# Four neighbouring tokens in one partition: 2 KB rows in transfers, every fourth column in TensorE operands

**Trace summary.** The page is one execution under the profiler, slowest core; times in us unless marked ns, Lnnn a source line. Parts: engine busy times, 40 slices in busy tenths (PEclk is TensorE's granted clock), DMA queues, the critical chain, the costliest instruction groups (busy, mean ns, idle before and its releaser), DMA issues.

```text
span 512.7 us, 6327 instructions
## 1 busy us (share of the span) xinstructions
PE 436.2 (85%) x2100; PEld 252.6 (49%) x2100; DVE 391.2 (76%) x756; ACT 271.4 (53%) x450; POOL 288.7 (56%) x205
## 2 busy tenths in 40 slices
PE   0848578776786989999999999999999999998890
PEld 0524234342476453745465475456547547555560
DVE  7676488489897899879959978987995995854317
ACT  3568583472311538455753745656385385337352
POOL 3982095134748828375565837638566674645530
PEclk9969879799998899999999999999999999999996
DMA  8301947100036383292376449328536642334258
GB/s 219 107 0 31 226 134 164 42 1 0 21 101 170 98 197 69 61 238 61 75 162 170 74 98 224 45 82 193 124 81 159 173 85 51 96 67 78 20 101 248
DMA packets 46784, 55.70 MB, mean 109 GB/s; under 512 B 4832, under 2 KB 39072, under 8 KB 45728
## 3 DMA queue, kind: packets, MB, share of 16 engines
q1 hardware_dynamic: 35488, 46.38, 34.6%
q0 software_dynamic: 11264, 8.92, 11.8%
HBM read 42.44 MB, written 12.85 MB: 108 GB/s over the span
## 4 chain that ended last, share of the span: by engine, by line
PE 50%; DVE 26%; ACT 8%; DMA 6%; issue 6%; POOL 2%; SPq 1%; POOLq 0%; DVEq 0%; ACTq 0%
PE pY L1451 8%; PE pG L1439 6%; PE pU L1440 5%; PE pR L1258 5%; DVE state L600 5%; PE pR L1327 4%; DVE rs L609 3%; ACT tmp L1127 3%; PE pR L1319 3%; DVE mix L592 3%; DMA state<-v_dram 3%; PE pO L1284 2%; DVE state L625 2%; PE pG L1338 2%; PE pU L1339 2%
## 5 line engine op out<-in xcount | busy, mean ns | idle before, releaser
L495 POOL DMA_INDIRECT moe_sum<-y,idx x64 | 115.0, 1797 | 94.3 <-DVE y L806 77.6
L600 DVE TENSOR_TENSOR_SCAN state<-dec,state 128x512 f32<-128x512 f32 x64 | 91.1, 1423 | 1.2 <-POOL state L471 1.2
L1109 ACT ACTIVATE second<-pG,ex_bias 128x512 f32<-128x512 f32 x64 | 44.2, 690 | 69.4 <-PE pU L1440 69.2
L797 DVE SCALAR_TENSOR_TENSOR second<-pU,ex_bias,second 128x512 f32<-128x512 f32 x64 | 47.3, 738 | 32.6 <-PE pY L1451 23.1
L1451 PEld LDWEIGHTS pY<-second 128*128 128x128 f32 x496 | 57.4, 192 | 13.3 <-issue 7.2
L1451 PE MATMUL pY<-second 128*128 128x128 f32 x496 | 58.6, 276 | 3.6 <-DVE second L797 2.0
L609 DVE TENSOR_TENSOR rs<-r,state 128x512 f32<-128x512 f32 x64 | 45.6, 713 | 5.1 <-PE pO L1284 4.8
L483 POOL DMA_INDIRECT tmp<-row_table,idx x32 | 38.8, 1212 | 16.1 <-issue 8.9
L483 POOL DMA_INDIRECT second<-row_table,idx x32 | 36.6, 1144 | 9.3 <-issue 8.9
L507 POOL TENSOR_TENSOR gl<-second 128x512 f32<-128x512 f32 x12 | 18.4, 1534 | 35.4 <-ACT second L1092 31.6
L1258 PE MATMUL pR<-mix,w_rkvg 128*128 128x512 f32 x64 | 35.1, 648 | 0.0
(11 more groups left out here) (212 smaller groups left out, 849.3 us busy)
## 6 DMA issues: line engine op xcount, KB each, us to landing
state<-v_dram SPq DMA_DIRECT2D x8, 2048.0 KB
second<-in_ex_gu SPq DMA_DIRECT2D x16, 512.0 KB, 5.1
second<-in_ex_dn SPq DMA_DIRECT2D x16, 256.0 KB, 2.6
row_table<-xa SPq DMA_DIRECT2D x8, 288.0 KB, 9.4
state<-in_x SPq DMA_DIRECT2D x4, 512.0 KB, 5.7
v_dram<-v_sb SPq DMA_DIRECT2D x8, 256.0 KB
moe_sum<-y SPq DMA_DIRECT2D x8, 256.0 KB, 2.4
xa<-in_x SPq DMA_DIRECT2D x8, 256.0 KB, 13.8
```

The lines of the kernel that those rows point to most:

```text
L495: G.indirect_dma_start(moe_sum[:, :], bass.IndirectOffsetOnAxis(ap=idx[:, e * NB + q:e * NB + q + 1], axis=0), y[:, e % 2, q, :], None, co ...
L600: V.tensor_tensor_scan(kvS[:, i, 1:SEG + 1], dec[c % 2], kvS[:, i, 1:SEG + 1], kvS[:, i, 0:1], ALU.mult, ALU.add).then_inc(scan_done, 1)
L797: V.scalar_tensor_tensor(hid[:, f, :], pU[f % 2][:, :], ex_bias[:, 1, e * NF + f:e * NF + f + 1], sg[:, f % 2, :], ALU.add, ALU.mult).then ...
L1109: A.activation(sg[:, f % 2, :], pG[f % 2][:, :], ACT.Silu, bias=ex_bias[:, 0, e * NF + f:e * NF + f + 1]).then_inc(sg_ready, 1)
```

**Timings so far.**

| | before |
|---|---|
| median of 3 runs | 513.89 us (509.94 to 515.15) |
| the profiled execution's own time | 514.51 us |
| span of its trace | 512.7 us |
| mean granted TensorE clock | 0.956 of full speed |
| PE busy (matmul) | 436.2 us, 85% |
| PEld busy (weight load, overlaps PE) | 252.6 us, 49% |
| DVE busy | 391.2 us, 76% |
| ACT / POOL busy | 271.4 us, 53% / 288.7 us, 56% |
| chain that ended last, by engine | PE 50%, DVE 26%, ACT 8%, DMA 6%, issue 6%, POOL 2% |
| packets of DMA | 46784, of them 39072 under 2 KB; 55.70 MB |

**Reference program.**

```python
xn = layernorm(x)                                        # B, T, D = 2, 2048, 128
# branch s
h = rms_norm(xn, ln1_w); xx = shift(h) - h
r, k, v = (h + xx*mu_r) @ Wr, (h + xx*mu_k) @ Wk, (h + xx*mu_v) @ Wv
g = silu((h + xx*mu_g) @ Wg); w = w0 + tanh((h + xx*mu_w) @ wA) @ wB
decay = exp(-exp(w))
def step(S, inps):                                       # scan over the 2048 tokens
    kv = kt[..., :, None] * vt[..., None, :]
    o = einsum('bhk,bhkv->bhv', rt, S + u[None, :, :, None] * kv)
    return dt[..., None] * S + kv, o
s = xn + (group_norm(o) * g) @ Wo
s = s + gelu(rms_norm(s, ln2_w) @ ffn_w1) @ ffn_w2       # width 512
# branch m
scores = sigmoid(xn @ gate_w.T)
topk_score, topk_ids = top_k(scores.T, 512)              # per expert
eo = down(silu(gate(xn[topk_ids])) * up(xn[topk_ids])) * topk_score   # with biases, width 512
m = zeros.at[topk_ids].add(eo) + shared_expert(xn)       # width 256
return x + s * silu(m)
```

**Change tried.** The four tokens `4p` to `4p + 3` of a segment now lie in partition `p`, so that block `b` holds the tokens `4p + b`. Transfers of x, of the table, of `moe_sum` and of the output then have 2 KB (the table 2304 B) in one run per partition and segment in place of four runs of 512 B (576 B). Feature-major tiles keep the tokens in their order: turns into them write every fourth column of the bank, and stationary operands cut from them take every fourth column. The constants that give each place in the list its token number follow. The diff:

```diff
+        def every4(ap, b):
+
+            return ap.rearrange("p (q b) -> p b q", b=NB)[:, b]
...
                     sp.dma_start(xa[:, c * NB:c * NB + NB, 0:D], d["x"][c * SEG:c * SEG + SEG, :]
-                                 .rearrange("(b p) c -> p b c", p=P)).then_inc(x_again, 16)
-
-                xv = d["x"].rearrange("(q i p) c -> q p i c", p=P, q=4)
+                                 .rearrange("(p b) c -> p b c", b=NB)).then_inc(x_again, 16)
+
+                xv = d["x"].rearrange("(q s p b) c -> q p s (b c)", p=P, q=4, b=NB)
                 for q in range(4):
-                    sp.dma_start(x_in[:, QT * q:QT * q + QT, :], xv[q]).then_inc(x_loaded[q], 16)
+                    sp.dma_start(x_in[:, QT * q:QT * q + QT, :].rearrange("p (s b) c -> p s (b c)", b=NB),
+                                 xv[q]).then_inc(x_loaded[q], 16)
...
-                rv = rows[:, :].rearrange("(q i p) c -> q p i c", p=P, q=NSEG)
+                rv = rows[:, :].rearrange("(q p i) c -> q p i c", p=P, q=NSEG)
...
-                    sp.dma_start(moe_sum[c * SEG:(c + 1) * SEG, :].rearrange("(b p) c -> p b c", p=P),
+                    sp.dma_start(moe_sum[c * SEG:(c + 1) * SEG, :].rearrange("(p b) c -> p b c", b=NB),
...
-                view = lambda t: t.rearrange("(s b p) c -> s p b c", p=P, b=NB)
+                view = lambda t: t.rearrange("(s p b) c -> s p b c", p=P, b=NB)
...
-                        ins = X.matmul(pR[BANK["WO"]][:, b * P:(b + 1) * P], og[:, b * P:(b + 1) * P], w_o[:, :],
+                        ins = X.matmul(pR[BANK["WO"]][:, b * P:(b + 1) * P], every4(og, b), w_o[:, :],
...
-                        ins = X.transpose(pR[BANK["H2"]][:, b * P:(b + 1) * P], h2s[c][:, b, :], ident[:, :])
+                        ins = X.transpose(every4(pR[BANK["H2"]][:, :], b), h2s[c][:, b, :], ident[:, :])
...
-                            ins = X.matmul(pR[FO_BANK[c]][:, b * P:(b + 1) * P], gls[c][f][:, b * P:(b + 1) * P],
+                            ins = X.matmul(pR[FO_BANK[c]][:, b * P:(b + 1) * P], every4(gls[c][f], b),
...
-                            ins = X.matmul(pY[:, b * P:(b + 1) * P], shared_hid(n, f)[:, b * P:(b + 1) * P],
+                            ins = X.matmul(pY[:, b * P:(b + 1) * P], every4(shared_hid(n, f), b),
...
-                                X.matmul(bank[:, b * P:(b + 1) * P], shared_hid(c, f)[:, b * P:(b + 1) * P],
+                                X.matmul(bank[:, b * P:(b + 1) * P], every4(shared_hid(c, f), b),
...
-                        ins = X.matmul(bank[:, b * P:(b + 1) * P], selscore[:, b * P:(b + 1) * P], down_b[:, c, :],
+                        ins = X.matmul(bank[:, b * P:(b + 1) * P], every4(selscore[:, :], b), down_b[:, c, :],
...
-                        ins = X.transpose(pR[0][:, b * P:(b + 1) * P], gt[:, b * P:(b + 1) * P], ident[:, :])
+                        ins = X.transpose(pR[0][:, b * P:(b + 1) * P], every4(gt, b), ident[:, :])
...
-                        ins = X.transpose(pG[1][:, b * P:(b + 1) * P], score[:, b * P:(b + 1) * P], ident[:, :])
+                        ins = X.transpose(pG[1][:, b * P:(b + 1) * P], every4(score, b), ident[:, :])
...
-                        ins = X.transpose(pG[s % 2][:, b * P:(b + 1) * P], xa[:, NB * s + b, 0:D], ident[:, :])
+                        ins = X.transpose(every4(pG[s % 2][:, :], b), xa[:, NB * s + b, 0:D], ident[:, :])
...
-                        ins = X.transpose((pO, pU[0])[s % 2][:, b * P:(b + 1) * P], hrow[:, NB * s + b, :], ident[:, :])
+                        ins = X.transpose(every4((pO, pU[0])[s % 2][:, :], b), hrow[:, NB * s + b, :], ident[:, :])
...
-    base = np.repeat((seg * SEG + blk * P).ravel(), E)
-    c["tokval"] = (base[None, :] + k[:, None] - TOK // 2).astype(np.float16)
+    base = np.repeat((seg * SEG + blk).ravel(), E)
+    c["tokval"] = (base[None, :] + NB * k[:, None] - TOK // 2).astype(np.float16)
```

**After the run.** The kernel now needs 8.9% more time.

| | before | after |
|---|---|---|
| median | 514.52 us (509.94 to 516.29) | 560.67 us (558.5 to 563.21) |
| ratio, 95% interval | | 1.0892 (1.0842 to 1.0943) |
| span of the profiled execution | 512.7 us | 556.7 us |
| mean granted TensorE clock | 0.956 | 0.965 |
| PE busy / PEld busy | 436.2 / 252.6 us | 490.8 / 312.6 us |

The kernel became 9% slower, at a granted clock that is no lower, with a third fewer packets for the same 55.70 MB.

A forecast was written before the change was run, and what follows sets the result against it. It took TensorE to bound most of the chain from 200 to 470 us. From 514 us, transfers gave -2, operand loads nothing exposed and strided transpose writes +1: about 513 us, 80% range 507 to 540.

The forecast's parts named there:

- that the load would stay hidden: Dense FFN's down projection: 128 strided columns would load in some 72 ns, below the 112 of a pass; no exposed cost.
- the other side: The whole kernel becoming slower by over 1%, given a chance of 0.35.
- the strongest way to a slower time: 40 passes in each of eight segments: strided loads at half pace, 0.112 to about 0.21 us, 32 us more, 546 us.
- The transfers: Larger transfers at start and end, with table, sums and reloads having slack: together about -2 us.
- Landing of the first quarter of x: Kernel start, 3.79 us on the chain: a quarter of the descriptors may take 0.6 us off.
- the first piece of `moe_sum`: Kernel end, landing 3.1 us after issue: a faster load moves only the beginning of VectorE's work, by about 0.6 us.
- the later quarters: Rest of x at the start: they give nothing, as VectorE computes the statistics at its own pace.
- Writing every fourth column of a bank: Transposes with strided writes, without precedent in the rows read: allowed 1 us.

**Why the prediction was wrong.**

**The main cause.** In the projections that cost the time, a stationary operand that takes every fourth fp32 column loads more slowly than its pass otherwise runs, and so sets the pace. In the dense FFN's down projection the load went from 192 to 328 ns, and 32 passes from 3.57 to 7.34 us, 0.112 to 0.229 each. These passes lie on the chain. With the stride put into that projection alone, and every transfer left as before, the kernel took 544.01 us against 515.61 in the runs of before beside it; with all changed transfers kept and the operands packed, 514.08 us. The loss belongs to the operands; no loss from the transfers shows.

**The step that failed: that the load would stay hidden.** The prediction took 32 strided loads of 32 columns in 0.57 us, 18 ns each, assumed that they went through one port, and scaled this to 72 ns for 128 columns, below the 112 of a pass. Measured, a pass of 128 strided columns takes 0.229 us, or 1.79 ns a column. At that pace, as an estimate, a 32-column load lasts 1.79 x 32 = 57 ns, so loads 18 ns apart would overlap about threefold. The matmuls behind them go to four column groups in turn, so the spacing between such loads need not be the pace of one load. No run changed the groups; the overlap is worked out and not tested. The Trainium skill, page TensorE: Matmul & The Clock Gate, section Step-by-step: what each phase is for, describes separate read interfaces for the column groups of 32 and says that column tiling in four uses more of them. The trace agrees, as far as 18 against 57 ns tells. The duration had pointed the right way: 154 ns for 32 strided columns against 110 for packed ones, a row that the prediction read and then argued away. Nor did the rows show room to hide in: in the kernel before, the 224 packed loads of the FFN's projection are busy for 26.0 us, 0.116 each, beside 0.112 for a pass.

**The price of the other side was too small as well.** The prediction named the right mechanism as the strongest way to a slower time, at 320 passes x 0.1 = 32 us and 546 us. It counted only the dense FFN and the output projection. The shared expert and the bias sums ahead of the loop have 192 more strided passes (64 + 64 + 64); 512 x (0.229 - 0.112) = 60 us. The median rose by 560.67 - 514.52 = 46 us. Part of what is missing went into waits that were there already. The chain reaches the loop's first projection 15.1 us later, although 192 x 0.117 = 22.5 us would have been added by then: before, the chain had held a copy of v through memory, 13.39 us long at 175.71 us, and after the change that copy no longer lies on it. Of the shared expert's passes, 16 ran at a lower granted clock, where the stride cost them 0.34 us in all. In the first phases of the loop the period grows by 3.77 us, just the FFN's part; the eight passes of the output projection, 0.9 us more, are hidden there. At the end three more FFN projections start, 3 x 3.77 = 11.3 us, and the span grows by 9.05.

**Why two works and four does not.** With a stride of two in the dense FFN's down projection alone, the load took 197 ns, the 32 passes 3.76 us, and the kernel's time did not change (1.000, 0.9949 to 1.0051). The Trainium skill, page Advanced Engine Details and Errata, section Memory Cachelines, says that SBUF has lines of 16 bytes and needs two hits on one to absorb the latency. In the dense FFN's projection both runs agree: a stride of two leaves two fp32 words of such a line (197 ns), a stride of four leaves one (329 ns). The same section says that a non-contiguous access to PSUM slows matmuls significantly; here the measurement differs, as turns that write every fourth column of a bank took 274 ns and those that write adjoining ones 274 ns. That the 16-byte line is the cause was not tested beyond these two strides. And not every strided load is slow: the turn of the expert slots, four passes with one load each, also takes every fourth column as its stationary operand after the change, and its passes last as long as before (granted clock 0.90 and 1.00 in these stretches; first before, then after):

```profile
129.39 0.64 PE L1395 MATMUL pR<-ident,tmp 128*128 128x128 f32 x4
131.74 0.64 PE L1400 MATMUL pR<-ident,tmp 128*128 128x128 f32 x4
```

Why these escape stays open. The cost is shown for projections, whose fp32 matmuls are recorded as two passes.

**What held.** The transfers were forecast at about -2 us. With the operands packed the kernel with the larger rows was 0.5% faster by the ratio (0.12 to 0.9%), 1.5 us between the medians, although VectorE there also writes one operand in another order, 1117 in place of 758 ns each time. That the total came out near -2 us is partly luck, as two of its terms were smaller than allowed. Landing of the first quarter of x, allowed 0.6 us, went from 3.79 to 3.36 in the changed kernel; the first piece of `moe_sum`, allowed 0.6 us, was ready 2.77 in place of 3.08 us after its issue with the operands packed. VectorE's own pace behind the first quarter of x is unchanged, so the later quarters gave nothing, as argued. Writing every fourth column of a bank was allowed 1 us and cost nothing that shows (274 ns a turn either way).

**What to carry to other kernels.**

Before a layout saves descriptors at the price of a strided stationary operand, look at the pass time beside the load's pace: where a short matmul (128 moving columns here) hides a load of nearly its own length, a slower load is exposed. Take a load's pace from loads of the same width into the same part of the array; here the duration pointed the right way and the spacing did not. The stride could be avoided at little cost here, as work that is pointwise over tokens may keep the block order of the transfer: writing the turns side by side took 560.67 to 514.08 us, together with one reordered write on VectorE that costs about 0.36 us in each of eight segments.

**What the hardware showed.**

The strided load's pace did not follow TensorE's clock. The shared expert's down projection takes 16 passes for a segment. Stretches with such passes, by window (window, length, busy us of each engine, granted clock, DMA share, GB/s), first two of before and then three of after:

```profile
75.30:78.60 3.30, 3.30 (x18) 3.29 (x17) 3.06 (x3) 2.00 (x5) 3.30 (x3) 0.55 0.00 0
85.00:87.00 2.00, 2.00 (x18) 1.95 (x18) 1.90 (x5) 0.49 (x2) 1.32 (x1) 1.00 1.17 262
```

```profile
74.50:78.10 3.60, 3.60 (x18) 3.60 (x17) 3.08 (x3) 2.00 (x5) 3.60 (x3) 0.60 0.00 0
84.60:88.40 3.80, 3.80 (x17) 3.80 (x18) 3.66 (x10) 0.46 (x1) 1.32 (x1) 1.00 1.07 233
109.30:113.30 4.00, 4.00 (x18) 4.00 (x18) 3.86 (x10) 2.02 (x6) 1.26 (x1) 0.78 0.00 0
```

Those 16 passes on the chain, again before and then after:

```profile
75.31 3.25 PE pY L1349 x16
...
85.03 1.89 PE pY L1349 x16
```

```profile
74.54 3.59 PE pY L1354 x16
...
84.60 3.83 PE pY L1354 x16
...
109.34 3.94 PE pY L1354 x16
```

At a granted clock of 0.55, mostly the lower level of 1.2 GHz, packed passes take 3.25 us and at 1.00 (2.4 GHz) 1.89. Strided ones take 3.59 us at 0.60, 3.94 at 0.78 with no transfer running, and 3.83 at 1.00. At the lower level the strided load is nearly hidden behind the slower pass, and at the higher one the kernel does not get the faster pass. So the same stride cost 0.34 us in the first stretch and 1.94 in the second.
